# Feed-forward head sums moved to GpSimd, VectorE's steps in another order, value inputs rearranged by GpSimd, and tile 0's selection among the last two attention pairs

## The edit

GpSimd sums the four heads of a tile completely, in three additions instead of two, and in a steady step the tensor engine transposes one matrix instead of two; in the drain one of the sums is left to the transposes as before. The four gate products of VectorE become two that cover two heads each, and the factor 1/sum of the softmax moves into ScalarE's silu. The two negations and the comparison for experts over the limit move from VectorE to GpSimd, the feed-forward normalization from VectorE to ScalarE. VectorE's selection steps stand in a new order. The tensor engine takes the expert dot products ahead of the transposes, and ScalarE copies the transposed weights behind its exponentials. In attention the rearrangement of the value inputs (`operand_v`) moves from VectorE to GpSimd, and the selection of tile 0 is spread over the last two pairs.

```diff
 def ffn_norm(t):
     wait_alone(pool, f_stats, 2 * t + 2, "pool")
+    if not isinstance(t, int) or t > 0:
+        wait_alone(pool, f_norm, t, "pool")
     nc.gpsimd.tensor_scalar(frs[:], fmv[:, 1:2], EPS, None, ALU.add).then_inc(f_rstd, 1)
-    pool.wait_ge(f_rstd, 2 * t + 1)
+    nc.gpsimd.tensor_scalar(fnm[:], fmv[:, 0:1], -1.0, None, ALU.mult).then_inc(f_rstd, 1)
+    pool.wait_ge(f_rstd, 3 * t + 2)
     nc.gpsimd.tensor_tensor(frs[:], frs[:], half[:, 0:1], ALU.pow).then_inc(f_rstd, 1)
+def negatives(t):
+    wait_alone(pool, f_sel, t * SEL_LEN + SEL_TOP, "pool")
+    nc.gpsimd.tensor_scalar(ntop[:], top[:, :, :, 0:1].rearrange("p a h k -> p a (h k)"), -1.0, None,
+                            ALU.mult).then_inc(f_arg, 1)
+    wait_alone(pool, f_sel, t * SEL_LEN + SEL_BEST, "pool")
+    nc.gpsimd.tensor_scalar(nbest[:], best[:, :, 0:1].rearrange("p h k -> p (h k)"), -1.0, None,
+                            ALU.mult).then_inc(f_arg, 1)
...
-def group(n0, last):
+def operand_v(k, g):
+    wait_alone(pool, a_v, k + 1, "pool")
+    pool.wait_ge(g_aT, 2 * GROUPS - 2)
+    dst = aTv[:].rearrange("p c (t n) -> p c t n", n=P)
+    src = aT_all[:, :, bass.ds(g * TOK, TOK)]
+    nc.gpsimd.tensor_copy(dst[:, :, :, 0:QB],
+                          src[:, :, 0:TPG * QB].rearrange("p c (t n) -> p c t n", n=QB)).then_inc(g_slotv, 1)
+    nc.gpsimd.tensor_copy(dst[:, :, :, QB:P],
+                          src[:, :, TPG * QB:TOK].rearrange("p c (t n) -> p c t n", t=TPG)).then_inc(g_slotv, 1)
+def group(n0, g, last):
     for m in range(PAIRS - 1 if last else PAIRS):
+        if m == PAIRS - 1:
+            operand_v(n0 + m, g + 1)
         pair(n0 + m, m % 2, (m + 1) % PAIRS, None if last and m + 2 >= PAIRS else (m + 2) % PAIRS,
              not last or m + 3 < PAIRS)
         if last and PAIRS - 4 <= m < PAIRS - 2:
             ffn_norm(m - (PAIRS - 4))
+            pool.wait_ge(f_rstd, 3 * (m - (PAIRS - 4)) + 3)
 with pool.Fori(0, GROUPS - 1) as g:
-    group(g * PAIRS, False)
-group((GROUPS - 1) * PAIRS, True)
+    group(g * PAIRS, g, False)
+group((GROUPS - 1) * PAIRS, GROUPS - 1, True)
+negatives(0)
...
-def add_pair(t, k):
-    pool.wait_ge(f_wh, 4 * t + 2 * k + 2)
-    if k == 0:
+def add_heads(t, into, other):
+    if into == 1:
+        pool.wait_ge(f_wh, 4 * t + 2)
         pool.wait_ge(f_last, t + 1)
-    nc.gpsimd.tensor_tensor(wh[:, 2 * k, :], wh[:, 2 * k, :], wh[:, 2 * k + 1, :], ALU.add).then_inc(f_sum, 1)
+    elif other == 2:
+        pool.wait_ge(f_wh, 4 * t + 4)
+    else:
+        pool.wait_ge(f_sum, 3 * t + 2)
+    nc.gpsimd.tensor_tensor(wh[:, into, :], wh[:, into, :], wh[:, other, :], ALU.add).then_inc(f_sum, 1)
...
 def counts(t):
+    wait_alone(pool, f_tix, 2 * t + 1, "pool")
+    nc.gpsimd.tensor_scalar(over[:], tixf[:], float(EX), None, ALU.is_ge).then_inc(f_over, 1)
     pool.wait_ge(f_ohx, 3 * t + 1)
-    pool.wait_ge(f_cnt, 2 * t + 2)
+    pool.wait_ge(f_cnt, t + 1)
     nc.gpsimd.tensor_tensor(ohx[:], ohx[:], count[:].unsqueeze(2).broadcast_to([P, RH, EX, TOPK]),
                             ALU.mult).then_inc(f_ohx, 1)
+    pool.wait_ge(f_over, t + 1)
+    if not isinstance(t, int) or t > 0:
+        pool.wait_ge(f_last, t)
     nc.gpsimd.tensor_tensor(chov[:], chosen[:], over[:].unsqueeze(3).broadcast_to([P, RH, TOPK, TOPK]),
                             ALU.mult).then_inc(f_ohx, 1)
...
 def step(t, slot, a, b, c, d):
     prob_slot[0] = 1 - slot
+    if b and c:
+        negatives(t + 1)
     if b:
         probabilities(t + 1, 0)
...
     if c:
-        add_pair(t, 0)
+        add_heads(t, 1, 0)
     if b:
         probabilities(t + 1, 2)
         probabilities(t + 1, 3)
     if c and not (isinstance(t, int) and t >= TILES - 2):
-        add_pair(t, 1)
+        add_heads(t, 3, 2)
+        add_heads(t, 3, 1)
...
+def ffn_stats(t):
     wait_alone(dve, f_hid, t + 1, "dve")
-    nc.vector.bn_stats(fst[:], x).then_inc(f_stats, 1)
+    nc.vector.bn_stats(fst[:], hid[:, bass.ds(t, 1), :].rearrange("p a d -> p (a d)")).then_inc(f_stats, 1)
+def ffn_mean(t):
     wait_alone(dve, f_stats, 2 * t + 1, "dve")
+    if not isinstance(t, int) or t > 0:
+        wait_alone(dve, f_rstd, 3 * t, "dve")
     nc.vector.bn_aggr(fmv[:], fst[:]).then_inc(f_stats, 1)
-def ffn_norm(t):
-    dve.wait_ge(f_rstd, 2 * t + 2)
-    nc.vector.tensor_scalar(fn[:], hid[:, bass.ds(t, 1), :].rearrange("p a d -> p (a d)"), fmv[:, 0:1],
-                            frs[:], ALU.subtract, ALU.mult).then_inc(f_norm, 1)
...
-def pair(k, s, c1, c3, c4, next_v=None, tile=None):
+def pair(k, s, c1, c3, c4, tile=None):
     if c1:
         row_min(k + 1, 0, 1 - s)
         row_min(k + 1, 1, 1 - s)
-    if next_v is not None:
-        wait_alone(dve, a_v, k + 1, "dve")
-        dve.wait_ge(g_aT, 2 * GROUPS - 2)
-        operand_v(next_v)
-    if c1 and tile != 2:
+    if tile in (2, 3):
+        probs_copy(k, 0)
+    if tile == 2:
+        key_tops(0, 0)
+        candidates(0)
+        probs_copy(k, 1)
+        key_indices(0, 0)
+        divide(k + 1, 0, 1 - s)
+        best_pairs(0)
+        divide(k + 1, 1, 1 - s)
+        without_best(0)
+        return
+    if tile == 3:
+        chosen_pairs(0)
+        chosen_rows(0)
+        probs_copy(k, 1)
+        pair_counts(0)
+        key_distances(0)
+        ranks(0)
+        softmax_sum(0)
+        return
+    if c1:
         divide(k + 1, 0, 1 - s)
     if c3:
         qk_scale(k + 3, 1 - s)
     if tile in (0, 1):
         ffn_hid(tile, tile)
-    if tile == 3:
-        positions(0, 0)
+        ffn_stats(tile)
+        ffn_mean(tile)
     probs_copy(k, 0)
-    if tile == 2:
-        best_scores(0, 0)
-        divide(k + 1, 0, 1 - s)
     if c1:
         divide(k + 1, 1, 1 - s)
     probs_copy(k, 1)
     if c4:
         qk_norms(k + 4)
-    if tile in (0, 1):
-        ffn_norm(tile)
...
-softmax_sum(0)
-chosen_pairs(0)
-pair_counts(0)
-ranks(0)
...
-def gates(t, h):
-    dve.wait_ge(f_px, 4 * t + h + 1)
-    x = pxy[:, h].rearrange("p x y -> p (x y)")
-    nc.vector.scalar_tensor_tensor(
-        out=x, in0=psum[:, 2 * 512:4 * 512], scalar=rz[:, h:h + 1], in1=x, op0=ALU.mult,
-        op1=ALU.mult).then_inc(f_gate, 1)
+def gates(t, k):
+    dve.wait_ge(f_px, 4 * t + 2 * k + 2)
+    x = pxy[:, 2 * k:2 * k + 2].rearrange("p h x y -> p h (x y)")
+    nc.vector.tensor_tensor(x, psum[:, 2 * 512:4 * 512].unsqueeze(1).broadcast_to([P, 2, EXPERTS]), x,
+                            ALU.mult).then_inc(f_gate, 1)
...
-    if h == 0 and (not isinstance(t, int) or t > 0):
-        dve.wait_ge(f_trw, t)
+    if isinstance(t, int) and t == TILES - 1:
+        if h < 2:
+            dve.wait_ge(*((f_sum, 3 * t - 2), (f_trw, t))[h])
+    elif not isinstance(t, int) or t > 0:
+        dve.wait_ge(*((f_sum, 3 * t - 2), (f_sum, 3 * t), (f_sum, 3 * t), (f_trw, t))[h])
...
     other = 1 - slot
     if c:
         last_dots(t)
-        for h in range(RH):
-            gates(t, h)
+        for k in range(2):
+            gates(t, k)
     if b:
-        best_scores(t + 1, other)
+        key_tops(t + 1, other)
     if c:
         weights(t, 0)
     if b:
-        positions(t + 1, other)
+        candidates(t + 1)
+        key_indices(t + 1, other)
+        best_pairs(t + 1)
+    if a:
+        ffn_hid(t + 2)
+    if b:
+        without_best(t + 1)
+    if a:
+        ffn_stats(t + 2)
     if c:
         weights(t, 1)
     if a:
-        ffn_hid(t + 2)
+        ffn_mean(t + 2)
     if b:
-        softmax_sum(t + 1)
+        chosen_pairs(t + 1)
+        chosen_rows(t + 1)
+        pair_counts(t + 1)
     if c:
         last_expert(t)
     if b:
-        chosen_pairs(t + 1)
-    if a:
-        ffn_norm(t + 2)
-    if b:
-        pair_counts(t + 1)
+        key_distances(t + 1)
     if c:
         weights(t, 2)
     if d:
         finish(t - 1)
+    if b:
+        softmax_sum(t + 1)
     if c:
         weights(t, 3)
     if b:
...
+def ffn_norm(t):
+    ac.wait_ge(f_rstd, 3 * t + 3)
+    nc.scalar.activation(fnb[:], fnm[:], ACT.Copy, scale=frs[:]).then_inc(f_mean, 1)
+    ac.wait_ge(f_mean, t + 1)
+    nc.scalar.activation(fn[:], hid[:, bass.ds(t, 1), :].rearrange("p a d -> p (a d)"), ACT.Identity,
+                         bias=fnb[:], scale=frs[:]).then_inc(f_norm, 1)
...
         qk_copies(k + 3, 1 - s)
-    if tile in (1, 2):
-        sim_copy(tile - 1, tile - 1, tile - 1)
+    if tile == 1:
+        sim_copy(0, 0, 0)
+    if tile == 2:
+        fT_copy(1, 1, 1)
     if c2:
         exps(k + 2, 0, s)
     if tile == 3:
-        exponentials(0, 0)
-        indices(0)
+        pair_exps(0, 0)
     ac.wait_ge(a_o, 2 * k + 2)
     nc.scalar.copy(oT[:, m, bass.ds(g * TOK, TOK)], bank[7][:, 0:TOK]).then_inc(a_oT, 1)
+    if tile in (0, 1):
+        ffn_norm(tile)
+    if tile == 2:
+        key_exps(0, 0)
+        indices(0)
+        sim_copy(1, 1, 1)
...
 def silu(t, h):
-    ac.wait_ge(f_gate, 4 * t + h + 1)
-    nc.scalar.activation(gsil[:, h].rearrange("p x y -> p (x y)"),
```

(93 more changed lines are left out.)

## The computation

```python
def _L0_ffn_ref(hidden_states, W_up, W_down, W_q, keys, down_embed, up_embed):
    ...
    sim = jnp.einsum('pbthn,hkpn->pbthk', q, keys)             # 2 halves, 4 heads, 64 keys
    scores_xy, idx_xy = jax.lax.top_k(sim, K)                  # K = 8
    sx, sy = (scores_xy[0], scores_xy[1])
    ...
    all_scores = (sx[..., :, None] + sy[..., None, :]).reshape(b, t, h, K * K)
    scores, pk = jax.lax.top_k(all_scores, K)
    indices = jnp.take_along_axis(all_idx, pk, axis=-1)        # clamped to 1024 experts
    de = down_embed[indices]
    ue = up_embed[indices]
    w = jax.nn.silu(jnp.einsum('btd,bthkd->bthk', hidden_states, de) * jax.nn.softmax(scores, axis=-1))
    experts_states = jnp.einsum('bthk,bthkd->btd', w, ue)
    dense = jnp.einsum('bti,di->btd', jax.nn.silu(jnp.einsum('btd,id->bti', hidden_states, W_up)), W_down)
    return dense + experts_states
```

## The kernel as it stood

| | before |
|---|---|
| median of three runs | 622.46 us |
| the profiled execution, its own time / its span | 621.2 / 619.4 us |
| busy over the span: TensorE, VectorE, ScalarE, GpSimd | 582.9, 535.6, 444.5, 378.8 us |
| attention, 215 to 312 us: TensorE, VectorE, ScalarE, GpSimd busy | 96.81, 86.99, 82.59, 63.24 of 97 us |
| head of the feed-forward stage, 340 to 361 us: TensorE, VectorE busy | 13.59, 18.94 of 21 us, clock 0.76 |
| VectorE, one instruction: normalization L613; negations L628, L634 and comparison L662 | 0.41; 0.17 us each |
| GpSimd, one sum of heads L442 | 2.36 us |
| ScalarE, a load of a function table | 1.28 us |

### Its profile

One profiled execution on the slowest core, in us unless ns is written; L12 is line 12 of the kernel. 1 busy time (PEld: TensorE's weight loads), 2 busy tenths in 40 slices (PEclk: granted clock), 3 DMA queues, 4 the chain that ended last, 5 costly groups with the idle time before them and its releaser, 6 DMA issues.

```text
span 619.4 us, 14445 instructions
## 1 busy us (share of the span) xinstructions
PE 582.9 (94%) x4369; PEld 481.0 (78%) x4369; DVE 535.6 (86%) x1811; ACT 444.5 (72%) x1352; POOL 378.8 (61%) x444
## 2 busy tenths in 40 slices
PE   4887999999999999999989599999999999999997
PEld 4776999988898888899856178678778778777686
DVE  5885999989998999999788889899999999999881
ACT  4568899888888988889657484684684684674750
POOL 6775667666667666666515648468468468468450
PEclk9889999999999999999999699999999999999899
DMA  8920000000000000000002010110110120000000
GB/s 281 388 98 0 3 2 2 2 4 1 3 1 3 2 3 1 2 2 3 1 2 92 11 34 1 36 34 0 34 34 0 34 77 16 0 9 10 0 10 18
DMA packets 14463, 19.37 MB, mean 31 GB/s; under 512 B 1458, under 2 KB 12226, under 8 KB 13636
## 3 DMA queue, kind: packets, MB, share of 16 engines
q1 hardware_dynamic: 14404, 18.64, 8.9%
HBM read 12.87 MB, written 1.57 MB: 23 GB/s over the span
## 4 chain that ended last, share of the span: by engine, by line
PE 80%; DVE 9%; issue 3%; ACT 3%; POOL 3%; DMA 1%; SPq 0%; DVEq 0%; ACTq 0%; POOLq 0%
PE psum L1152 14%; PE psum L1223 6%; PE psum L1242 6%; PE psum L1371 6%; PE psum L1365 6%; PE psum L1173 6%; PE psum L1162 6%; PE psum L1345 5%; PE psum L1196 5%; PE psum L1183 5%; PE psum L1359 4%; PE psum L1236 3%; PE psum L1352 3%; PE psum L1207 3%; DMA oT<-patches 1%
## 5 line engine op out<-in xcount | busy, mean ns | idle before, releaser
L433 POOL TENSOR_TENSOR pxy<-epx 128x1024 f32<-128x1024 f32 x48 | 90.3, 1903 | 74.8 <-ACT epx L910 74.8
L368 POOL TENSOR_TENSOR pbias<-dist,slope 96x292 f32<-96x292 f32 x64 | 72.0, 1127 | 22.8 <-POOL kT L358 9.6
L353 POOL TENSOR_TENSOR rn<-rn,half 128x12 f32<-128x12 f32 x32 | 73.4, 2292 | 2.7
L787 DVE SCALAR_TENSOR_TENSOR wh<-psum,gsil 128x1024 f32<-128x1024 f32 x48 | 58.5, 1220 | 10.3 <-PE psum L1352 7.8
L1152 PE MATMUL psum<-Wq_sb,xnT_all 128*128 128x128 f32 x384 | 62.3, 285 | 2.3 <-ACT kT L885 2.3
L877 ACT ACTIVATE up_sb<-up_sb,rowmin 96x98 f32<-96x98 f32 (+1 forms) x128 | 51.7, 408 | 13.3 <-DVE rowmin L581 13.3
L1152 PE MATMUL psum<-Wkv_sb,aT_all 128*128 128x128 f32 x384 | 59.0, 277 | 0.0
L877 ACT ACTIVATE S<-S,rowmin 96x98 f32<-96x98 f32 (+1 forms) x128 | 51.7, 407 | 9.2 <-DVE rowmin L581 9.2
L771 DVE SCALAR_TENSOR_TENSOR pxy<-psum,rz,pxy 128x1024 f32<-128x1024 f32 x48 | 58.2, 1275 | 0.0
L1152 PEld LDWEIGHTS psum<-Wq_sb,xnT_all 128*128 128x128 f32 x384 | 51.4, 194 | 6.6 <-ACT qT L883 2.8
L442 POOL TENSOR_TENSOR wh<-wh 128x1024 f32<-128x1024 f32 x22 | 52.0, 2365 | 6.9 <-DVE wh L796 6.9
(11 more groups left out here) (155 smaller groups left out, 1531.7 us busy)
## 6 DMA issues: line engine op xcount, KB each, us to landing
oTs<-oT SPq DMA_DIRECT2D x8, 512.0 KB, 3.5
Wkv_sb<-Wkv SPq DMA_DIRECT2D x2, 1024.0 KB, 10.8
oT<-patches SPq DMA_DIRECT2D x4, 384.0 KB, 5.7
out<-hid SPq DMA_DIRECT2D x12, 128.0 KB, 1.7
Wq_sb<-Wq SPq DMA_DIRECT2D x1, 1024.0 KB, 7.9
Wout_sb<-Wout SPq DMA_DIRECT2D x1, 1024.0 KB, 12.5
Wup_sb<-WupT SPq DMA_DIRECT2D x1, 1024.0 KB, 14.1
down_sb<-downT SPq DMA_DIRECT2D x1, 1024.0 KB, 15.6
```

Source lines behind the costliest of these rows:

```text
L353: nc.gpsimd.tensor_tensor(rn[:], rn[:], half[:, 0:4 * TPG], ALU.pow).then_inc(a_rn, 1)
L368: nc.gpsimd.tensor_tensor(pbias[:, hh, :], dist[:], slope[:, bass.ds(m * 2 + hh, 1)].broadcast_to([QB, SC]), ALU.mult).then_inc(a_bias, 1)
L433: nc.gpsimd.tensor_tensor(pxy[:, h], e[:, h * EX:(h + 1) * EX].unsqueeze(2).broadcast_to([P, EX, NKEY]), e[:, RH * EX + h * NKEY:RH * EX + ...
L787: nc.vector.scalar_tensor_tensor(out=wh[:, h, :], in0=psum[:, at * 512:at * 512 + EXPERTS], scalar=0.0, in1=gsil[:, h].rearrange("p x y -> ...
```

## Measured

The edit saved 0.8% of the run time.

The changed kernel takes 616.8 us (median of five runs, 614.34 to 618.04) against 622.3 us before: ratio 0.992, 95% interval 0.9894 to 0.9947. It is faster by 5.5 us. The forecast was 611 us. The profiled execution has a span of 614.7 us against 619.4 us.

What follows compares the result with a forecast made beforehand. The tensor engine was taken to bound the feed-forward steps, with VectorE nearly as full. From 622.5 us, 6.3 for nine steps, 2 for the tenth and 3 at the head were subtracted: 611 us, range 605.5 to 616.5.

Steps and rivals of the forecast that it cites:

- VectorE's relief: Steady step: VectorE loses normalization (0.41 us), two negations and a comparison (0.17 each), 0.4 of gate products; near 21.6 us remains.
- 0.7 us a step: Feed-forward steps: transposes save 0.87 us, later weight copies charged 0.2 us; 6.3 us over nine steps.
- the 0.4 us estimated: Steady step: making two gate-product instructions of four takes 0.4 of 4.85 us off VectorE.
- GpSimd has room: Steady step: GpSimd can take a third sum of 2.36 us, having waited 6.0 us for ScalarE's exponentials.
- the value inputs cost nothing: Attention: rearranged value inputs gain nothing, since the tensor engine is already busy 96.81 of 97 us.
- 3 us at the head: Feed-forward start: tile 0's selection, done in holes of the last two attention pairs, gives about 3 us.
- 2 us in the tenth step: Tenth step: expert products go ahead of the 1.66 us wait for a GpSimd sum and slow transposes; 2 us.

Runs made afterwards that it cites:

- the kernel with both repairs: Changed kernel with both divisions of the last pair ahead of the index search and the drain's gate products in four again: 613.27 us against 617.08 us.

## Looking back

### Why the forecast was too low: the step was right, the head and the end were not

**Main cause of what was measured.** The kernel went from 622.3 to 616.8 us because TensorE, which was full in the feed-forward steps, transposes one matrix a step instead of two: the step went from 23.36 to 22.68 us, eight steps by 5.48 us. With the second matrix transposed again and all else as changed, a step took 23.36 us and the kernel 623.92 us against 621.38 us before on that chip. The rest of the change cost about as much as it gave: the head lost 2.07 us, and what follows the last steady step gained 1.37. That the eight steps alone equal the whole gain is chance. Whether they would have come without VectorE's relief was not tried.

**Right: 0.7 us a step.** The forecast took 0.87 us off for the transposes and charged 0.2 us because ScalarE copies the transposed weights later. It measured 0.68 us: the up product behind that copy grew from 3.45 to 3.65 us in the chain, and with two matrices transposed again it was back at 3.46 us. The joined gate products went from 4.85 to 4.48 us, near the 0.4 us estimated.

**Right: GpSimd has room, the value inputs cost nothing.** GpSimd's third sum fits without a wait in the chain. From 215 to 312 us, in attention, TensorE is busy 96.72 us, against 96.81 before, while VectorE's share there fell only from 86.99 to 86.09 us.

**Wrong: 3 us at the head.** The forecast let the selection of tile 0 run in the holes of the last two attention pairs, and expected about 3 of the 5.3 us back that it had filled behind them (328.98 to 334.29 us). The head became 2.07 us longer. Two things were wrong.

First, the term was too large by the order of the change itself: the counts, the key distances and their reduction stayed behind the last attention pair. From VectorE's last copy of an attention result to its first gate product it took 6.07 us before and 5.54 us after, a gain of 0.5 us and not of 3. This is read from the rows and the order; no kernel was run with these steps ahead of the last pair as well.

Second, the forecast counted VectorE's durations as fixed, and they were not. With the selection done earlier, GpSimd's two products of 1.9 us each began at 323.35 us, in the middle of the last pair's divisions, and the four divisions took 4.23 instead of 0.91 us. Attention ended 2.2 us later, and TensorE then ran the first dense product partly at half clock, 5.41 instead of 3.84 us. By the rows the 2.07 us are 1.58 lost up to VectorE's last copy, 0.53 gained behind it, and 1.02 lost from the first gate product to the first steady projection, where VectorE waited 1.34 us for ScalarE's silu, which stood behind that dense product. With GpSimd's products put off until VectorE had chosen tile 0's rows, the divisions took 0.91 us and the head was as long as before the change, 55.86 against 55.92 us; with the divisions moved ahead of the searches it was 55.25 us. With the divisions ahead and, in the drain, four gate products instead of two, the head was 56.52 us against 57.99 us for the changed kernel beside it; there the first dense product still ran at a lower clock, in 6.46 us. So of the 5.1 us by which the head missed, 1.5 to 2.7 us were shown by taking the meeting with the divisions away.

What else the meetings cost was read from rows, not tried. In the kernels without the held divisions the products held another instruction instead (the key distances at 2.92 for 1.22 us; the choice of rows at 2.38 for 0.68 us), and in the first feed-forward step, whose pace VectorE sets, the choice of pairs took 1.86 instead of 0.42 us beside the next tile's products. No kernel was run in which those meetings were gone too.

The Trainium skill, "GPSIMD Engine Reference", section "Key points", says that GpSimd shares its SBUF interfaces with VectorE, in contention with instructions in a 2-port mode or with two SBUF inputs. The trace agrees for two SBUF inputs: 1.87 for 0.42 us in a comparison of two SBUF tensors. The divisions, with one SBUF tensor, were held as well, 4.23 for 0.91 us; in which mode they ran the trace does not show. The Trainium skill, "Trainium Architecture — The Big Picture", section "What this means for kernel authors", calls it an exclusive lock and no bandwidth split. The trace agrees here as well: a division of 0.3 us that met a product lasted 1.99 us, until that product was through, and did not merely run slower beside it.

**A miss that cost nothing: VectorE's relief in the steady steps.** The forecast left VectorE near 21.6 us of work a step. Its own rows (86.89 of 93 us busy, steps of 23.36 us, 1.3 us taken off) come to 20.5 us. It measured 88.92 of 93 us from 454 to 547 us, 21.7 us a step, so the number agrees by luck: VectorE's choice of pairs takes 1.87 us in nearly every step beside GpSimd's products, 1.45 us more than before, about what the change relieved VectorE of. Its busy time over the span stayed at 535.4 us, against 535.6. It costs no time, because TensorE sets the step.

**Half: 2 us in the tenth step.** It gave 1.0 us (from gate product to gate product 23.98 us before, 22.97 after). TensorE's wait for the sum and its slow transposes are gone as forecast, but other engines set this step now. VectorE stands idle 1.41 us until ScalarE's indices come, and then the key distances take 2.28 for 1.22 us beside GpSimd's product of counts (579.86 to 581.23 us). The place of the expert products did not give it by itself: with these still ahead and two matrices transposed again the step took 23.98 us, though there the expert products themselves ran at a lower clock (5.40 us, against 3.70 in the changed kernel).

```profile
578.48 0.90 DVE L701 TENSOR_TENSOR ohx<-iox,tixf 128x512 f32<-128x512 f32 x1 [1.41 <-ACT tiy L999]
...
580.04 2.28 DVE L710 TENSOR_TENSOR dif<-ioy,tiy 128x2048 f16<-128x2048 f16 x1
```

**Overlooked: the drain.** Joining the four gate products into two saves VectorE 0.37 us of 4.85 us, but the first silu then waits for a product twice as long. In the drain, where no next tile fills the wait, the stretch from the first gate product to the last up product grew from 19.29 to 20.05 us; with four products in the drain alone it was 19.14 us.

**The sum.** Forecast -6.3 (nine steps) - 2 + 0 - 3 = -11.3 us; the profiled executions give -5.48 for eight steps, -1.11 for the ninth (22.23 to 21.12 us from projection to gate product), -1.01 for the tenth, +0.76 for the drain and +2.07 for the head, -4.8 us. The head is 5.1 us of the miss, the tenth step 1.0 and the drain 0.8; nine steps gave 0.3 more than forecast. With the divisions ahead and the drain's products apart, the kernel took 613.27 us beside 617.08 us for the changed one on the same chip.

### What to carry to other kernels

Before a step of VectorE is moved or advanced, list what GpSimd does at that time. In these kernels divisions of an SBUF tensor and operations on two SBUF tensors waited until the GpSimd product that they met was through, and a GpSimd queue started earlier brought the meeting to a new place. Check also which instructions really stand behind the last wait in the new order: here most of the selection still did. Where TensorE set the pace such a wait was free, so such moves belong in the steady part and not at a head or a drain where VectorE sets the end. Joining instructions saved 0.4 of 4.9 us here, but made the reader wait for twice the work: keep the pieces apart where the reader stands on the chain.

### What the runs showed of the hardware

- A VectorE instruction was held by one GpSimd instruction and went through at the border to the next: the third of the four divisions, begun at 323.43 us, ended as the first product did, the fourth began at 325.26 us and was held by the second product until 327.25 us. In the tenth step the choice of pairs met the last 0.5 us of the first of two products and took 0.76 us.
- Not all are held. The gate products, with one input in PSUM, took 4.48 us beside GpSimd's products and sums in the steady steps (542.56 to 547.04 us); beside its products a copy from PSUM took 0.75 us (325.10 us in the kernel with both repairs), and the reduction of the key distances, though its tensors all lie in SBUF, 2.27 to 2.29 us in all twelve tiles.
- It works the other way too: beside VectorE's key distances GpSimd's small comparison took 1.22 us in the steady steps, and 0.29 us at 327.22 us, where VectorE only replaced the best scores.
- The clock at the stage's start: in all four profiled executions with the held divisions the first dense product ran partly at 1.2 GHz (granted clock 0.53 to 0.67 from 328 to 334 us) and took 5.41 to 6.14 us; with the divisions unheld it took 3.84 us twice (granted clock 1.00) and 6.46 us once (0.67). TensorE had stood idle for 1.98 us ahead of the last transposes in the held case. In the two kernels with the divisions ahead, the same up to there, it stood idle for 1.64 and 1.63 us ahead of the last product of attention; the first ran on at the lower clock, the second at the full one. So the held divisions do not alone decide the clock.
